# Recommender tower on one core: which couple of fields the first stage looks up by matmul, and which queue loads its tables

## The chip, the cores and the metric

One Trainium2 chip, one core. The metric is the device time of one execution in microseconds (us), as a median of several runs. TensorE is called PE here, VectorE DVE, ScalarE ACT, GpSimd POOL and SyncE SP; a "q" behind an engine's name means its DMA-issuing side. All data are 32-bit floats.

## The reference

```python
e = jnp.stack([tbl_0[ids[:, 0]], ..., tbl_31[ids[:, 31]]], axis=1)   # 1024 x 32 x 64
p, q = e[:, ids_x, :], e[:, ids_y, :]                                # the 496 pairs of fields
z = jnp.einsum('bpj,bpj->bp', jnp.einsum('bpi,pij->bpj', p, w), q)   # one 64x64 matrix a pair
h = jnp.concatenate([z, dense_ctx], axis=1)                          # 496 + 16 features
h = jnp.maximum(h @ W_top1 + b_top1, 0.0)
h = jnp.maximum(h @ W_top2 + b_top2, 0.0)
y = h @ W_top3
```

Each of 1024 samples has 32 embeddings of 64 numbers. For every pair of fields, one embedding goes through a 64x64 matrix and is multiplied element by element with the other, and the sum over 64 gives a feature. Three dense layers follow. Four fields (numbers 0, 1, 2 and 7, `SMALL`) have tables of 1000 rows.

## The kernel before

The batch is cut into five stages of 128, 128, 256, 256 and 256 samples (`STAGES`). Within a stage there are 31 steps (numbered 0 to 30). The 32 fields, put in an order of the kernel's own (`ORDER`), form 16 couples (0 to 15): two fields side by side in 128 partitions.

**How embeddings come in.** POOL gathers 128 rows of a table with one indirect DMA (L377). PE transposes the gathered rows (L601) into one of two banks, `tps` or `zacc`. ACT copies the bank into `xs` (L408), then copies 32-row pieces into `quarters` (L446, eight to sixteen copies) and 64-row pieces into `special` (L426 to L434). Two couples treated so are a *bundle* (in stage 1 four). `BUNDLES` says before which step each bundle is transposed; its entries are (step, first couple, couples). The bundles of stage 0 are called b0 to b7 here, in order: b0 has couples 0 and 1, b1 couples 2 and 3, b2 couples 4 and 5, and so on. During the first bundles the two banks alternate: b0 in `tps`, b1 in `zacc`, b2 in `tps`, b3 in `zacc`.

**The looked-up bundle.** One bundle of stage 0 isn't gathered. Its four fields are the four with small tables, which are loaded whole (four DMAs of 250 KB, L396, 125 partitions of 2 KB each, two on each of the semaphores `tables_loaded[0]` and `tables_loaded[1]`). DVE makes one-hot matrices out of the ids (L489, four instructions), and PE multiplies table by one-hot (L592, 16 matmuls for the first couple, 16 for the second). `LOOKED_UP` names the couples. In the kernel before they are 4 and 5, that is b2.

**Steps.** A step is eight matmuls of embeddings by weights into `pbuf` (L619), a DVE multiply of the result by `quarters` or `special` into `prod` (L516, L530), and later a sum over partitions, a matmul by a window of ones into `zacc` (L651). In stage 0 a step is one unit (one DVE instruction where it uses `quarters`), and `pbuf` has three buffers, so PE can be three units ahead of DVE. Step 0 uses the quarters of b1, steps 1 and 2 those of b2, steps 3 to 5 those of b3, step 6 the specials, steps 7 to 10 the quarters of b4. `SUMS_AT` says after which step which sums are done, in pairs (step, sums done by then). In the last stage POOL adds some of the products up (L384) ahead of the sums.

**Order.** Each engine runs its own list in program order, and semaphores link them. SP issues the loads of weights (L329) and others in the order of its code. `CLOCK_KEPT` gives a number of matmuls of zeros (L577) that PE runs ahead of a bundle. The trace has two rows for each matmul, one for each transpose.

Of the kernel before, what the change touches and what calls it, by code (L numbers as in the profile page):

```python
# [27 lines left out]
MLP_GROUPS = 7  # L28


LOOKED_UP = (4, 5)
SMALL = (0, 1, 2, 7)
OTHERS = [f for f in range(FIELDS) if f not in SMALL]
ORDER = [*OTHERS[:8], *SMALL, *OTHERS[8:]]
K_ROWS, K_TILES = 125, 8

STAGES = ((0, 128), (128, 128), (256, 256), (512, 256), (768, 256))


BUNDLES = (  # L40
# [5 lines left out]
)  # L46

SUMS_AT = (
# [6 lines left out]
)  # L55

FOLDS_AT = (
# [10 lines left out]
    0, 1, 2, 3, 4, 5, 7, 8, 10, 11, 12, 13, 14, 15, 16, 17, 18, 20, 21, 23, 24, 25, 26, 27, 28, 29  # L68
)

CLOCK_KEPT = (24, 4, 0, 0, 0, 0)

MLP_STAGE, MLP_AT = 3, (5, 7, 13, 19, 20, 22, 30)
LAST = len(STAGES) - 1
# [59 lines left out]
def units_before(s, k=0):  # L134

    return sum(STEPS * STEP // parts(t) for t in range(s)) + (k * STEP // parts(s) if k else 0)
# [51 lines left out]
def looked_up(b):  # L188
    _, s, first, _ = ALL_BUNDLES[b]
    return s == 0 and first in LOOKED_UP  # L190

# [28 lines left out]
def build(nc, out, ids, tables, wtiles, wtop1, btop1, wtop2, btop2, wtop3, dense_rows, eye, ones, ones4,  # L220
# [5 lines left out]
    with ctx:  # L226
# [6 lines left out]
        def sem(name):  # L233
            return ctx.enter_context(nc.semaphore(name))
# [28 lines left out]
        def table_at(n):  # L263
            return zs[0:K_ROWS, n // 2, n % 2 * COLS:(n % 2 + 1) * COLS]

        def one_hots(c):
            at = RING - (len(LOOKED_UP) - c) * 2 * K_TILES * P
            return prod[0:K_ROWS, at:at + 2 * K_TILES * P].rearrange("p (f t c) -> p f t c", t=K_TILES, c=P)
# [7 lines left out]
        first_ids_loaded = sem("first_ids_loaded")  # L276
# [6 lines left out]
        gathered = [sem(f"gathered{b}") for b in range(len(ALL_BUNDLES))]  # L283
        weights_loaded = [sem(f"weights_loaded{s}") for s in range(W_RING)]
        some_ids_loaded = sem("some_ids_loaded")
        tables_loaded = [sem(f"tables_loaded{c}") for c in range(len(LOOKED_UP))]
        numbers_loaded = sem("numbers_loaded")
# [25 lines left out]
        def ys(h):  # L313

            return h1s[:, h, 0:P]

        def bank_of(b):

            return zacc if b < BUNDLES_BEFORE_SUMS and b % 2 else tps
# [3 lines left out]
        @block.sync  # L323
        def _(sp):
            def load_weights(b):
                if b >= W_RING:

                    sp.wait_ge(products, units_before(*divmod(b - W_RING + 1, STEPS)))
                sp.dma_start(weights[:, b % W_RING, :], wtiles[b % STEPS]).then_inc(weights_loaded[b % W_RING], 16)  # L329

            sp.dma_start(idx[:, 0:2 * COUPLES], ids[:, 0:2 * COUPLES]).then_inc(first_ids_loaded, 16)
            sp.dma_start(ident[:], eye).then_inc(ident_loaded, 16)
            load_weights(0)
            sp.dma_start(numbers[:], row_numbers).then_inc(numbers_loaded, 16)
            sp.dma_start(some_ids[:, 0:COLS], small_ids.to_broadcast([P, COLS])).then_inc(some_ids_loaded, 16)
            load_weights(1)

            sp.wait_ge(tables_loaded[1], 16 * 2)
            for b in range(2, W_FIRST):
                load_weights(b)  # L340
            sp.wait_ge(gathered[1], 16 * 4)
            sp.dma_start(idx[:, 2 * COUPLES:], ids[:, 2 * COUPLES:]).then_inc(ids_loaded, 16)
            sp.dma_start(window[:], ones).then_inc(windows_loaded, 16)
            sp.dma_start(window4[:], ones4).then_inc(windows_loaded, 16)
            for s in range(len(STAGES)):
                for k in range(STEPS):
                    now = STEPS * s + k
                    for b in range(W_FIRST if now == 0 else now + W_RING - 1, now + W_RING):
                        if b < STEPS * len(STAGES):
                            load_weights(b)  # L350
                    if now == DENSE_LOADED_AT:
                        sp.dma_start(dense[:], dense_rows).then_inc(dense_loaded, 16)
                    if now == MLP_LOADED_AT:
                        for to, of in ((wt1, wtop1), (wt2, wtop2), (wt3, wtop3), (b1, btop1), (b2, btop2)):
                            sp.dma_start(to[:], of).then_inc(mlp_loaded, 16)
            for h in range(HALVES):
                sp.wait_ge(relu_done, MLP_GROUPS * (h + 1))
                sp.dma_start(out[QUAD * h:QUAD * (h + 1), :], ys(h)[0:P:32, :]).then_inc(y_stored, 16)
            sp.wait_ge(y_stored, 16 * HALVES)
# [26 lines left out]

        @block.scalar
        def _(act):
            for c, j in enumerate(LOOKED_UP):
                if c == 0:  # L390

                    act.wait_ge(first_ids_loaded, 16)
                else:
                    act.wait_ge(gathered[0], 16 * 4)
                for f in range(2):
                    act.dma_start(table_at(2 * c + f), tables[2 * j + f].rearrange("(p t) e -> p (t e)", t=K_TILES)  # L396
                                  ).then_inc(tables_loaded[c], 16)

            def copy_bundle(b):
                tps = bank_of(b)  # L400
# [83 lines left out]
        def _(dve):  # L484
            def one_hots_of_couple(c):
                dve.wait_ge(some_ids_loaded, 16)
                for f in range(2):
                    n = 2 * c + f
                    nc.vector.tensor_tensor(  # L489
                        one_hots(c)[:, f, :, :],  # L490
                        some_ids[0:K_ROWS, n * P:(n + 1) * P].rearrange("p (o c) -> p o c", o=1).to_broadcast(
                            [K_ROWS, K_TILES, P]),
                        numbers[0:K_ROWS, :].rearrange("p (t o) -> p t o", o=1).to_broadcast([K_ROWS, K_TILES, P]),
                        ALU.is_equal).then_inc(one_hot, 1)
# [54 lines left out]
            dve.wait_ge(numbers_loaded, 16)  # L549
            for c in range(len(LOOKED_UP)):  # L550
                one_hots_of_couple(c)
# [11 lines left out]
        def _(pe):  # L563
# [9 lines left out]
            def keep_clock(bank, matmuls):  # L573

                pe.wait_ge(zeroed, 1)
                for n in range(matmuls):
                    nc.tensor.matmul(bank[:, 0:P], zeros, zeros, start=True, stop=True)  # L577

            def transpose_bundle(b, groups):
                _, s, first, couples = ALL_BUNDLES[b]  # L580
                bank_is_free(b, groups)
                tps = bank_of(b)
                if b < len(CLOCK_KEPT):
                    keep_clock(tps, CLOCK_KEPT[b])
                if looked_up(b):
                    for j in range(first, first + couples):
                        c = LOOKED_UP.index(j)
                        pe.wait_ge(one_hot, 2 * c + 2)
                        pe.wait_ge(tables_loaded[c], 2 * 16)
                        for t in range(K_TILES):  # L590
                            for f in range(2):
                                done = nc.tensor.matmul(tps[EMBED * f:EMBED * (f + 1), (j - first) * P:(j - first + 1) * P],  # L592
                                                        table_at(2 * c + f)[:, t * EMBED:(t + 1) * EMBED],
                                                        one_hots(c)[:, f, t, :], start=(t == 0), stop=(t == K_TILES - 1))
                    done.then_inc(transposed, 1)
                    return
                start, chunks = first_chunk(s, first), couples * STAGES[s][1] // P
                pe.wait_ge(ident_loaded, 16)
                pe.wait_ge(gathered[b], 16 * 2 * chunks)
                for c in range(chunks):  # L600
                    done = nc.tensor.transpose(tps[:, c * P:(c + 1) * P], rows[:, (start + c) % ROWS_RING, :],  # L601
                                               ident[:])
                done.then_inc(transposed, 1)
# [211 lines left out]
```

## Time and profile before

| what | us |
|---|---|
| median of 3 runs | 422.98 (422.29 to 424.00) |
| the profiled execution, whole | 422.35 |
| its span, first to last instruction | 420.3 |
| PE busy | 405.1 |
| DVE busy | 333.7 |
| POOL busy | 308.4 |
| ACT busy | 183.4 |

The profiled execution is 2.05 us longer than its span, and 0.63 us under the median of the runs. An engine's busy time says how much of the span it had an instruction in work; what ended the waits between says who set the pace there.

### The profile page before, as it was taken

What the parts mean: (1) busy time and instruction counts of PE and PEld (TensorE: products, weight loads), DVE (VectorE), ACT (ScalarE), POOL (GpSimd) and SP (SyncE); (2) the same over time, 40 slices, a digit from 0 to 9 for tenths busy, and PEclk for the clock granted to TensorE, in tenths of its full rate; (3) what the DMA queues carried; (4) which work ended last, traced back from release to release, by engine and by line L of the source; (5) the groups of instructions that cost most, each with busy time, mean ns of one, the idle gap of its engine ahead of it and who ended that gap; (6) DMA issues with size and microseconds to landing.
All of it is one profiled execution on the core that took longest, in us unless ns stands there. A gap on an engine that the chain in (4) does not pass through costs nothing.

```text
span 420.3 us, 11627 instructions
## 1 busy us (share of the span) xinstructions
PE 405.1 (96%) x4822; PEld 298.0 (71%) x4822; DVE 333.7 (79%) x370; ACT 183.4 (44%) x506; POOL 308.4 (73%) x282
## 2 busy tenths in 40 slices
PE   8779998999999999999999999999999999999997
PEld 7668997998887677676765666657666677767542
DVE  1259767689988889999999799949899978999400
ACT  0497557390755365324752145515628454000022
POOL 6777777777777777777777777777777998959400
PEclk9899999999999999999999999999999999999999
DMA  4488666576658444445344354333444423320000
GB/s 144 122 277 277 189 194 201 147 212 204 199 131 269 124 115 129 132 122 126 102 106 121 76 127 100 103 78 103 121 104 102 132 76 101 125 77 2 2 2 0
DMA packets 32843, 53.34 MB, mean 127 GB/s; under 512 B 7644, under 2 KB 7908, under 8 KB 32664
## 3 DMA queue, kind: packets, MB, share of 16 engines
q1 hardware_dynamic: 24208, 43.31, 33.0%
q0 software_dynamic: 8064, 8.27, 10.4%
q10 hardware_dynamic: 520, 1.02, 0.7%
q8 instruction: 39, 0.64, 0.6%
q14 instruction: 12, 0.10, 0.1%
HBM read 52.57 MB, written 0.00 MB: 125 GB/s over the span
## 4 chain that ended last, share of the span: by engine, by line
PE 81%; ACT 9%; issue 3%; DVE 3%; DMA 2%; POOL 1%; ACTq 0%; DVEq 0%
PE pbuf L619 48%; PE zacc L651 19%; ACT quarters L446 5%; PE tps L601 4%; PE pbuf L658 3%; PE tps L658 3%; DVE prod L516 2%; PE tps L664 2%; PE pbuf L664 2%; DVE prod L539 1%; DMA rows<-tbl_d,idx 1%; ACT xs L408 1%; POOL rows L377 1%; DMA idx<-ids_d 0%; ACT L408 0%
## 5 line engine op out<-in xcount | busy, mean ns | idle before, releaser
L377 POOL DMA_INDIRECT rows<-tbl_d,idx x252 | 247.4, 982 | 78.7 <-issue 75.3
L516 DVE TENSOR_TENSOR prod<-pbuf,quarters 128x1024 f32<-128x1024 f32 x224 | 259.2, 1214 | 44.6 <-PE pbuf L619 29.8
L619 PE MATMUL pbuf<-xs,weights 64*128 64x256 f32 (+1 forms) x2480 | 245.4, 346 | 5.0 <-DVE prod L516 2.6
L619 PEld LDWEIGHTS pbuf<-xs,weights 64*128 64x128 f32 x2480 | 198.1, 189 | 48.8 <-issue 28.9
L651 PE MATMUL zacc<-prod,window 128*32 128x256 f32 (+1 forms) x1968 | 91.5, 332 | 2.1 <-ACT zs L452 1.8
L446 ACT ACTIVATE quarters<-tps 32x256 f32<-32x256 f32 (+1 forms) x256 | 86.0, 336 | 2.7
L651 PEld LDWEIGHTS zacc<-prod,window 128*32 128x32 f32 x1968 | 55.7, 110 | 32.3 <-issue 7.6
L384 POOL TENSOR_TENSOR prod<-prod 128x1024 f32<-128x1024 f32 x26 | 60.7, 2363 | 6.9 <-DVE prod L516 6.5
L408 ACT ACTIVATE xs<-tps 128x512 f32<-128x512 f32 (+1 forms) x33 | 18.6, 565 | 81.0 <-PE tps L601 80.8
L539 DVE TENSOR_TENSOR prod<-prod 128x512 f32<-128x512 f32 (+1 forms) x76 | 42.4, 607 | 0.1
L452 ACT ACTIVATE zs<-zacc 128x256 f32<-128x256 f32 (+1 forms) x15 | 5.1, 341 | 77.5 <-PE zacc L651 77.4
L601 PE MATMUL tps<-ident,rows 128*128 128x128 f32 x120 | 20.1, 287 | 2.3 <-DMA rows<-tbl_d,idx 2.3
L530 DVE TENSOR_TENSOR prod<-pbuf,special 128x512 f32<-128x512 f32 (+1 forms) x40 | 21.6, 571 | 0.3 <-PE pbuf L619 0.3
L601 PEld LDWEIGHTS tps<-ident,rows 128*128 128x128 f32 x120 | 12.5, 141 | 11.4 <-issue 10.7
L658 PE MATMUL tps<-zs,wt 128*128 128x512 f32 x32 | 14.8, 604 | 0.0
L658 PE MATMUL pbuf<-zs,wt 128*128 128x512 f32 x32 | 14.2, 598 | 0.0
L530 DVE TENSOR_TENSOR prod<-pbuf,xs 128x512 f32<-128x512 f32 (+1 forms) x20 | 11.4, 572 | 1.5 <-PE pbuf L619 1.5
L545 DVE TENSOR_TENSOR zs<-zacc,dense 128x256 f32<-128x256 f32 (+1 forms) x5 | 1.8, 363 | 12.4 <-PE zacc L651 12.4
L658 PEld LDWEIGHTS pbuf<-zs,wt 128*128 128x128 f32 x32 | 5.9, 190 | 7.4 <-issue 7.4
L460 ACT ACTIVATE h1s<-pbuf,b 128x512 f32<-128x512 f32 x4 | 2.7, 687 | 18.9 <-PE pbuf L658 18.9
L489 DVE TENSOR_TENSOR prod<-wt,numbers 125x1024 f32<-125x1024 int32 x4 | 4.6, 1219 | 7.9 <-DMA wt<-small_ids_d 7.9
L658 PEld LDWEIGHTS tps<-zs,wt 128*128 128x128 f32 x32 | 5.8, 190 | 7.1 <-issue 7.1
(34 smaller groups left out, 125.4 us busy)
## 6 DMA issues: line engine op xcount, KB each, us to landing
weights<-wtiles_d SPq DMA_DIRECT2D x155, 256.0 KB
rows<-tbl_d,idx POOLq DMA_INDIRECT x252, 2.9
wt<-wtop_d SPq DMA_DIRECT2D x1, 1024.0 KB
zs<-tbl_d ACTq DMA_DIRECT2D x4, 250.0 KB
dense<-dense_d SPq DMA_DIRECT2D x1, 512.0 KB, 4.5
wt<-wtop_d SPq DMA_DIRECT2D x1, 512.0 KB
wt<-small_ids_d SPq DMA_DIRECT2D x1, 256.0 KB, 6.2
idx<-ids_d SPq DMA_DIRECT2D x1, 112.0 KB
```

Source lines behind the costliest of these rows:

```text
L377: pool.indirect_dma_start(rows[:, c % ROWS_RING, f * EMBED:(f + 1) * EMBED], None, tables[2 * j + f], bass.IndirectOffsetOnAxis(ap=idx[:, ...
L384: nc.gpsimd.tensor_tensor(both[:, :, 0, :], both[:, :, 0, :], both[:, :, 1, :], ALU.add).then_inc(pool_folded, 1)
L408: nc.scalar.activation(xs[:, slot:slot + couples, 0:cols], of, ACT.Copy).then_inc(x_ready, 1)
L446: done = nc.scalar.activation(quarters[PART * n:PART * (n + 1), number % Q_RING, part, 0:cols], of[at:at + PART, n // 2 * cols:(n // 2 + 1 ...
L516: done = nc.vector.tensor_tensor(to, of, q, ALU.mult)
L530: done = nc.vector.tensor_tensor(to[:, :, h, :], of, q, ALU.mult)
L539: nc.vector.tensor_tensor(both[:, :, 0, :], both[:, :, 0, :], both[:, :, 1, :], ALU.add).then_inc(folded, 1)
L601: done = nc.tensor.transpose(tps[:, c * P:(c + 1) * P], rows[:, (start + c) % ROWS_RING, :], ident[:])
L619: done = nc.tensor.matmul(to[:, n, :], weights[a:a + EMBED, b % W_RING, duo * P:(duo + 1) * P], xs[a:a + EMBED, x_slot(s, i // 2), 0:cols] ...
L651: done = nc.tensor.matmul(zacc[32 * g:32 * (g + 1), 0:cols], ones_at, products_at(s, k, at, 1), start=(n == 0 and part == 0), stop=((n == ...
L658: done = nc.tensor.matmul(bank, wt1[:, kb, m * P:(m + 1) * P], zs[:, kb, h * COLS:(h + 1) * COLS], start=(kb == 0), stop=(kb == BLOCKS - 1))
L664: done = nc.tensor.matmul(bank, wt2[:, kb, m * P:(m + 1) * P], h1s[:, kb, :], start=(kb == 0), stop=(kb == H1 // P - 1))
```

## The change

The couples looked up are 2 and 3 (b1), in place of 4 and 5 (b2). `ORDER` puts the four small tables at couples 2 and 3 accordingly. b1 stands ahead of step 1 in place of step 2. The second pair of table loads moves from ACT's queue to SP's, ahead of the weights of steps 2 to 4, which no longer wait for these tables. The clock-keeping matmuls are 20 ahead of b0 (24 before), none ahead of b1 (4 before), 4 ahead of b2. Two sums move by a step or two.

```diff
-LOOKED_UP = (4, 5)
+LOOKED_UP = (2, 3)
...
-ORDER = [*OTHERS[:8], *SMALL, *OTHERS[8:]]
+ORDER = [*OTHERS[:4], *SMALL, *OTHERS[4:]]
...
-    ((0, 0, 2), (2, 2, 2), (2, 4, 2), (2, 6, 2), (5, 8, 2), (9, 10, 2), (14, 12, 2), (19, 14, 2)),
+    ((0, 0, 2), (1, 2, 2), (2, 4, 2), (3, 6, 2), (5, 8, 2), (9, 10, 2), (14, 12, 2), (19, 14, 2)),
...
-    ((16, 8), (22, 10), (23, 16), (32, 31)),
+    ((16, 8), (22, 9), (24, 16), (32, 31)),
...
-    ((7, 3), (10, 8), (13, 12), (16, 15), (19, 16), (21, 17), (22, 19), (24, 20), (26, 21), (28, 24), (38, 31)),
+    ((7, 3), (10, 8), (13, 12), (16, 15), (19, 16), (21, 17), (22, 19), (24, 20), (26, 22), (28, 24), (38, 31)),
...
-CLOCK_KEPT = (24, 4, 0, 0, 0, 0)
+CLOCK_KEPT = (20, 0, 4, 0, 0, 0)
...
+        def table_of(j, f):
+            return tables[2 * j + f].rearrange("(p t) e -> p (t e)", t=K_TILES)
...
-            sp.wait_ge(tables_loaded[1], 16 * 2)
+            sp.wait_ge(gathered[0], 16 * 4)
+            for f in range(2):
+                sp.dma_start(table_at(2 + f), table_of(LOOKED_UP[1], f)).then_inc(tables_loaded[1], 16)
             for b in range(2, W_FIRST):
                 load_weights(b)
-            sp.wait_ge(gathered[1], 16 * 4)
+            sp.wait_ge(gathered[2], 16 * 4)
...
-            for c, j in enumerate(LOOKED_UP):
-                if c == 0:
-
-                    act.wait_ge(first_ids_loaded, 16)
-                else:
-                    act.wait_ge(gathered[0], 16 * 4)
-                for f in range(2):
-                    act.dma_start(table_at(2 * c + f), tables[2 * j + f].rearrange("(p t) e -> p (t e)", t=K_TILES)
-                                  ).then_inc(tables_loaded[c], 16)
+
+            act.wait_ge(first_ids_loaded, 16)
+            for f in range(2):
+                act.dma_start(table_at(f), table_of(LOOKED_UP[0], f)).then_inc(tables_loaded[0], 16)
```

On PE, at the start of stage 0, the kernel before has this order (L601 a bundle's transposes, L619 the products of a step, L592 the look-up, L577 the matmuls of zeros):

```order
L577 MATMUL tps<-h2s 128x128 x23
L601 MATMUL tps<-ident,rows 128x128 [waits gathered0,ident_loaded]
L619 MATMUL pbuf<-xs,weights 128x128 [waits x_ready,weights_loaded0]
L619 MATMUL pbuf<-xs,weights 128x128 [waits x_ready,weights_loaded1]
L577 MATMUL zacc<-h2s 128x128 [waits zeroed,quarters_copied,x_ready]
L601 MATMUL zacc<-ident,rows 128x128 [waits gathered1,ident_loaded]
L592 MATMUL tps<-prod,zs 64x128 [waits one_hot,zeroed,tables_loaded0,quarters_copied,x_ready]
L592 MATMUL tps<-prod,zs 64x128 [waits tables_loaded1,one_hot]
L601 MATMUL zacc<-ident,rows 128x128 [waits ident_loaded,zeroed,gathered3,quarters_copied,x_ready]
```

Two bundles are in the banks after step 1 there: b1 by transposes, then b2 by look-up. In the changed kernel the same place on PE reads:

```order
L577 MATMUL tps<-h2s 128x128 x19
L601 MATMUL tps<-ident,rows 128x128 [waits gathered0,ident_loaded]
L619 MATMUL pbuf<-xs,weights 128x128 [waits x_ready,weights_loaded0]
L592 MATMUL zacc<-prod,zs 64x128 [waits one_hot,zeroed,tables_loaded0,quarters_copied,x_ready]
L592 MATMUL zacc<-prod,zs 64x128 [waits tables_loaded1,one_hot]
L619 MATMUL pbuf<-xs,weights 128x128 [waits x_ready,weights_loaded1]
L577 MATMUL tps<-h2s 128x128 [waits zeroed,quarters_copied,x_ready]
L601 MATMUL tps<-ident,rows 128x128 [waits gathered2,ident_loaded]
L619 MATMUL pbuf<-xs,weights 128x128 [waits x_ready,weights_loaded2]
L601 MATMUL zacc<-ident,rows 128x128 [waits ident_loaded,zeroed,gathered3,quarters_copied,x_ready]
```

The look-up stands behind step 0, and behind its second half stand step 1, the transposes of b2, step 2 and the transposes of b3.

On ACT, the start of the program before (the table load of L408 is the one for the Copy function):

```order
L396 DMA zs<-tbl_d 125x512 [waits first_ids_loaded]
L396 DMA zs<-tbl_d 125x512
L396 DMA zs<-tbl_d 125x512 [waits gathered0]
L408 ACT_TABLE_LOAD
L408 ACTIVATE xs<-tps 128x2x128 [waits transposed]
```

The same place of the changed kernel:

```order
L397 DMA zs<-tbl_d 125x512 [waits first_ids_loaded]
L397 DMA zs<-tbl_d 125x512
L408 ACT_TABLE_LOAD
L408 ACTIVATE xs<-tps 128x2x128 [waits transposed]
```

The function's table load no longer stands behind a wait for the first gather. On SP, the changed kernel has the two loads here, ahead of three loads of weights:

```order
L332 DMA weights<-wtiles_d 128x512
L343 DMA zs<-tbl_d 125x512 [waits gathered0]
L343 DMA zs<-tbl_d 125x512
L332 DMA weights<-wtiles_d 128x512 x3
L347 DMA idx<-ids_d 128x224 [waits gathered2]
```

In the kernel before the three loads of weights stood at this place behind a wait for `tables_loaded1`.

## Rows read from the trace of the kernel before

**Rows 1.** The page: busy us, share of the span and instructions

```profile
PE 405.1 (96%) x4822; PEld 298.0 (71%) x4822; DVE 333.7 (79%) x370; ACT 183.4 (44%) x506; POOL 308.4 (73%) x282
```

**Rows 2.** The chain that ended last, 18 to 34 us: start, us, what

```profile
18.78 0.23 PE zacc L601 x2
...
19.03 0.38 ACT xs L408
...
22.84 0.38 ACT xs L408
...
26.64 0.38 ACT xs L408
...
29.23 1.23 DVE prod L516
...
30.60 3.42 PE pbuf L619 x48
```

**Rows 3.** Timeline of PE, 0 to 27 us: start, us, what [idle before]

```profile
1.15 8.48 PE L577 MATMUL tps<-h2s 128*128 128x128 f32 x48 [1.15 <-DVE h2s L548]
11.62 0.41 PE L601 MATMUL tps<-ident,rows 128*128 128x128 f32 x2 [1.99 <-DMA rows<-tbl_d,idx]
14.02 3.67 PE L619 MATMUL pbuf<-xs,weights 64*128 64x128 f32 x32 [1.99 <-ACT xs L408]
17.62 1.16 PE L577 MATMUL zacc<-h2s 128*128 128x128 f32 x8
18.61 0.38 PE L601 MATMUL zacc<-ident,rows 128*128 128x128 f32 x2
18.93 3.71 PE L592 MATMUL tps<-prod,zs 125*64 125x128 f32 x64
24.07 0.41 PE L601 MATMUL zacc<-ident,rows 128*128 128x128 f32 x2 [1.43 <-DMA rows<-tbl_d,idx]
24.41 2.06 PE L619 MATMUL pbuf<-xs,weights 64*128 64x128 f32 x32
```

**Rows 4.** Timeline of ACT, SP's queue, DVE and POOL, 8 to 20 us

```profile
11.51 0.66 ACTq L396 DMA_DIRECT2D zs<-tbl_d  x2
12.20 1.28 ACT L408 ACT_TABLE_LOAD   x1 [12.20 <-DMA rows<-tbl_d,idx]
13.49 0.38 ACT L408 ACTIVATE xs<-tps 128x256 f32<-128x256 f32 x1
...
17.93 1.28 SPq L329 DMA_DIRECT2D weights<-wtiles_d  x3
...
8.93 4.63 DVE L489 TENSOR_TENSOR prod<-wt,numbers 125x1024 f32<-125x1024 int32 x4 [7.93 <-DMA wt<-small_ids_d]
...
13.55 0.94 POOL L377 DMA_INDIRECT rows<-tbl_d,idx  x1 [0.30 <-issue]
```

**Rows 5.** Stretches: busy by engine, PE clock, share of the 16 DMA engines, GB/s

```profile
13.00:13.50 0.50, 0.00 (x0) 0.00 (x0) 0.50 (x1) 0.49 (x2) 0.24 (x1) 1.00 0.33 57
...
14.50:15.00 0.50, 0.50 (x8) 0.50 (x7) 0.00 (x0) 0.48 (x3) 0.20 (x1) 0.50 0.92 172
...
17.50:18.00 0.50, 0.50 (x7) 0.38 (x4) 0.00 (x0) 0.00 (x0) 0.50 (x1) 1.00 0.46 82
...
20.00:20.50 0.50, 0.50 (x14) 0.50 (x10) 0.00 (x0) 0.48 (x3) 0.50 (x1) 1.00 1.05 402
```

**Rows 6.** DMA issues: KB of one, us from issue to landing

```profile
dense<-dense_d SPq DMA_DIRECT2D x1, 512.0 KB, 4.5
...
wt<-small_ids_d SPq DMA_DIRECT2D x1, 256.0 KB, 6.2
```

**Rows 7.** Timeline of DVE and PE, 33 to 46 us

```profile
33.96 11.39 DVE L516 TENSOR_TENSOR prod<-pbuf,quarters 128x1024 f32<-128x1024 f32 x10
...
34.32 5.55 PE L619 MATMUL pbuf<-xs,weights 64*128 64x128 f32 x80
```

**Rows 8.** Timeline of POOL and PE, last stage, 370 to 385 us

```profile
370.24 4.70 POOL L384 TENSOR_TENSOR prod<-prod 128x1024 f32<-128x1024 f32 x2 [2.10 <-DVE prod L516]
...
381.95 0.64 PE L651 MATMUL zacc<-prod,window 128*32 128x256 f32 x8
```

## The prediction

> **What bounds the kernel now.** First I read the page's busy times [rows 1]: PE is busy 405.1 of 420.3 us, 96%, and no other engine passes 79%. So PE has 15.2 us that aren't filled, and the question is how many of these lie at the start, where the change is made. Then the chain that ended last [rows 2]: from 19.0 to 29.2 us it does not run on PE but on ACT. ACT copies b1 at 19.03, b2 at 22.84, b3 at 26.64: 3.81 and 3.80 us a bundle, back to back. DVE then starts step 3 at 29.23, because that step needs the quarters of b3, and PE's next products follow at 30.60. Third, the timeline of PE [rows 3]: matmuls of zeros to 9.63, b0's transposes at 11.62 when its gather has landed, products of steps 0 and 1 at 14.02, b1's transposes at 18.61. Last, DVE and PE from 34 us on [rows 7]: DVE runs ten multiplies without a gap (1.14 us each), and PE gives five steps in 5.55 us, 1.11 a step, where it can do a step in 1.03 (two in 2.06, [rows 3]). So DVE paces PE there, and DVE's own start was set by ACT. I call the moment at which ACT begins to copy b1 T. Before, T is 19.03. What moves T moves step 3, the DVE run behind it, and with that all of PE's work: PE has hardly any gap later in which a delay could vanish.
>
> **ACT's table load leaves the path, for nothing.** Before, ACT issues two loads once b0 is gathered (11.51 to 12.17) and only then loads its function table (12.20, 1.28 us), so xs of b0 is copied at 13.49 though PE's transposes ended at 12.03 [rows 3, 4]. In the changed kernel the table load stands behind the first two loads with no wait, and is over before 5 us. The copy should start at about 12.07, 1.4 us earlier, and step 0's products at 12.6 (before, 14.02 came 0.53 after 13.49). This is a real gain of 1.4 us for step 0; whether it is worth anything depends on what T waits for.
>
> **The look-up takes the place of b1's transposes.** Its first half needs the first two one-hots and the tables loaded since the start. DVE made four one-hots from 8.93 in 4.63 us, so all are there at 13.56 [rows 4]. PE does step 0 in 1.03 us at the full 2.4 GHz, or 1.84 at 1.2 GHz (half of 3.67, in a stretch whose granted clock was 0.50, [rows 3, 5]), and is done at 13.6 to 14.4. Half a look-up is 3.71 / 2 = 1.86 us at full clock, at most double at half: the first half ends between 15.5 and 18.1. Then the second half needs the second pair of tables.
>
> **The tables decide.** Before, they were issued at 11.51 and 11.80, and SP, which waited for them, went on at 17.93 [rows 4]: about 6 us for 500 KB, while the DMA engines were hardly used (share 0.33 and 57 GB/s at 13.0 to 13.5, against 1.05 and 402 GB/s at 20.0 to 20.5, [rows 5]). A share near a third fits a transfer that runs on five or so of the 16. The Trainium skill, "DMA: Bandwidth & Descriptors", section "Why a DMA increments its semaphore by 16 and not by 1", states that such a DMA uses the largest number of engines up to 16 that divides the outer dimension, which for 125 partitions is 5; the trace agrees (0.33 is 5.3 of 16). By this rule the queue makes no difference and the landing stays near 17.9; if SP's queue spread them over all engines, the sum would be that of the fast rival below.
>
> From SP the issue is slightly slower: three issues took 1.28 us, 0.43 each, where ACT took 0.66 for two [rows 4]. I add 0.1 and take the landing at 18.0. The bounds: 512 KB on all engines took 4.5 us from its issue [rows 6], which would be 16.4 for the second issue at 11.9; and 256 KB took 6.2 us when other loads were in flight [rows 6]. For two such, one behind the other, I bound the landing at 11.9 + 6.2 + 2.1 = 20.2, where 2.1 us is 250 KB more at about 120 GB/s (a rate between the 57 and the 172 GB/s of [rows 5]). I keep to the row of the very same transfer. The weights of steps 2 to 4 are now issued behind the tables in the same queue, about 5 us earlier than before; they are needed at 22 us and later, and I cost them at nothing.
>
> So the second half runs 18.0 to 19.9, and T is 19.9 against 19.03: **+0.9 us**. The 1.4 us gained by ACT are spent by PE waiting, between the two halves, for the tables. Had the landing been at 17.1, T would be even.
>
> **Behind T.** ACT then needs b2 at T + 3.8 = 23.7. PE does step 1 (1.03), eight rows of zeros (at most 1.16, [rows 3]) and b2's transposes (0.4) from 19.9: ready at 22.5, provided that its gather has landed. It takes the POOL slot that b1's had (last one at 13.55, [rows 4]), which let PE transpose at 18.61 without waiting. b3 is needed at T + 7.6 = 27.5, and was there at 24.07 [rows 3]: 3.4 us of cover. Step 2 is 1.03 us in front of it. So ACT stays back to back, DVE starts step 3 at 30.1 instead of 29.23, and PE's products follow at 31.5 instead of 30.60. Each later bundle has its gather in the same POOL order as before, and PE comes later, not earlier, so no new wait for a gather arises. The delay is carried on by DVE's run without gaps and then by PE.
>
> **Edits costed at nothing.** The four matmuls of zeros fewer at the start: PE ends them about 1 us earlier, at 8.6, and then idles 3 us instead of 1.99 before b0; the price is one of clock only and belongs to the slow rival. Those moved from b1 to b2 lie under ACT's copy. Sum 9 goes from step 22 to step 24, sums 10 to 15 by one step: same matmuls, and PE has no gap to fill or make there. In the last stage one sum (step 21's) goes to after step 26, four matmuls, at about 382 us; POOL's addition for it is done at 374.94 [rows 8], 7 us before. Cover gone, it would cost PE that wait; I see none.
>
> **Sum.** 422.35 + 0.9 = 423.25 for the profiled execution, and in terms of the median, which is 0.63 above it, **423.9 us**. That is +0.2%; what a measurement of this kernel can tell from no change is about 0.5%, 2.1 us. So: no measurable change, with a lean to slower.
>
> **Rivals.** *Slow: PE's clock is at half during the second half of the look-up (15 in 100, with late tables 18).* Before, PE idled 1.99 us, did 0.41 us of transposes, idled another 1.99 us [rows 3], and then got 0.50 (1.2 GHz) from 14.02 until about 17.4; at 17.5 to 18.0 it had 1.00 again [rows 5]. In the changed kernel PE may be idle from 15.5 to 18.0, after 3 us of idleness ahead of b0. If the granted clock is 0.5 at 18.0, the second half costs 1.86 us more, T is 21.8, and the time 423.9 + 1.9 = 425.8. Tables that land at 20.2 give +3.1, 426.1. The Trainium skill, "TensorE: Matmul & The Clock Gate", section "HAM oscillation — how this bites in real kernels", states that waits for DMA between bursts of matmuls put the clock back to half each time; the trace agrees for 14.02, and by that rule alone this rival would be the likeliest. Against it: a fully busy half look-up stands right ahead of the wait, and before, PE sat idle for 1.43 us up to 24.07, and its next 32 rows still took 2.06 us, the fast rate [rows 3]. It decides from a landing or clock that puts T past 21.1.
>
> *Fast: the tables land early, spread over all engines (8 in 100).* Landing at 16.4 gives T = 18.3, -0.7 us, 422.3. Against it stands the share of 0.33. A gain of over 2.1 us would need T below 16.9, so tables at 15; with b3 gathered at 24.07 there would be little more to win even then. I leave 4 in 100 for faster by over 0.5%, mostly for what I don't see.
>
> *Nothing moves (8 in 100).* A delay of 0.9 us is taken up by slack that I overlook: 423.0.
>
> The forecast's own case has 66 in 100. Faster by over 0.5%: 0.04; within: 0.80; slower: 0.16. The range reaches to both rivals' prices: 422.1 to 426.2.
>
> **What would show it.** In the new trace: ACT's table load before 5 us, and its first copy at about 12.1. PE's L592 rows in two pieces, with a gap until about 18.0, ended by the loads of tables. ACT's copy of b1 at 19.9, b2 and b3 3.8 us apart behind it, DVE's step 3 at 30.1. SP's loads of weights right behind its two table loads, near 12.4. I am wrong if the two halves are not split by a wait, if T is under 19.0 or over 21, if the DMA share stays above 0.6 while the tables load with a landing near 16, or if the shift at 30 us is not the shift at the end.

## The result, and the profile after

The changed kernel took 426.64 us (median of 4 runs, 425.93 to 428.92) against 422.93: ratio 1.0089, 95% interval 1.0067 to 1.0110, slower by 0.9%. In a second group, measured on one chip with other kernels, it took 425.43 against 423.35: 1.0055 (1.0038 to 1.0073). The predicted 423.9 lies below both intervals. The first median is also above the upper end of the range, 426.2; the second, 425.43, is inside the range. The profiled execution took 425.93 us with a span of 424.1, 3.8 over the span before.

The page of the profile after, busy times (compare [rows 1]):

```profile
PE 407.3 (96%) x4814; PEld 299.5 (71%) x4814; DVE 333.8 (79%) x370; ACT 183.7 (43%) x506; POOL 308.4 (73%) x282
```

Nothing got busier by 3.8 us: time was lost in waiting and at a slower clock. The chain that ended last, after (start, us, what; compare [rows 2]):

```profile
6.75 5.64 DMA rows<-tbl_d,idx
...
12.79 7.17 DMA zs<-tbl_d
...
20.10 1.98 PE zacc L592 x32
...
22.11 0.38 ACT xs L408
...
28.51 1.24 DVE prod L516
...
29.88 2.08 PE pbuf L619 x16
```

Where ACT stood on the chain from 19.03 on, it now enters at 22.11, behind 7.2 us of waiting for tables. That is T, +3.08. The timeline of the changed kernel, 3 to 38 us (compare [rows 3, 4, 7]):

```profile
3.49 1.28 ACT L408 ACT_TABLE_LOAD   x1 [3.49 <-DMA idx<-ids_d]
...
12.41 0.67 SPq L343 DMA_DIRECT2D zs<-tbl_d  x2
12.53 0.64 PE L601 MATMUL tps<-ident,rows 128*128 128x128 f32 x2 [4.49 <-DMA rows<-tbl_d,idx]
13.13 1.49 SPq L332 DMA_DIRECT2D weights<-wtiles_d  x3
13.21 0.38 ACT L408 ACTIVATE xs<-tps 128x256 f32<-128x256 f32 x1 [8.43 <-PE tps L601]
13.74 2.08 PE L619 MATMUL pbuf<-xs,weights 64*128 64x128 f32 x16 [0.56 <-ACT xs L408]
15.75 3.68 PE L592 MATMUL zacc<-prod,zs 125*64 125x128 f32 x32
20.10 1.97 PE L592 MATMUL zacc<-prod,zs 125*64 125x128 f32 x32 [0.68 <-DMA zs<-tbl_d]
22.11 0.38 ACT L408 ACTIVATE xs<-zacc 128x256 f32<-128x256 f32 x1 [7.22 <-PE zacc L592]
...
29.88 2.08 PE L619 MATMUL pbuf<-xs,weights 64*128 64x128 f32 x16 [2.65 <-DVE prod L516]
31.89 0.69 PE L601 MATMUL tps<-ident,rows 128*128 128x128 f32 x2
32.32 3.54 DVE L516 TENSOR_TENSOR prod<-pbuf,quarters 128x1024 f32<-128x1024 f32 x3 [1.45 <-ACT quarters L446]
...
37.68 11.39 DVE L516 TENSOR_TENSOR prod<-pbuf,quarters 128x1024 f32<-128x1024 f32 x10
```

T's 3.08 us have three parts. b0's gather came at 12.4 instead of 11.5 (+0.9). From the tables' issue to their landing it took 7.6 us (12.41 to 19.96), where it took 6.4 before (11.51 to 17.93): +1.1. Behind the landing there had been 1.1 us to T (17.93 to 19.03), and now there are 2.1, half a look-up: +1.0. Not all of the 1.1 us could have been won back in this execution, though: the first half of the look-up ran at half clock and ended at 19.43, so PE waited only 0.68 us for the tables. DVE's step 3 then started at 32.32 against 29.23, the same +3.1. But DVE's long run started at 37.68 against 33.96, +3.7: another 0.6 us went between the two. The stretches say where (busy by engine, PE clock, DMA share, GB/s; compare [rows 5]):

```profile
16.00:17.00 1.00, 1.00 (x12) 1.00 (x12) 0.00 (x0) 0.00 (x0) 0.82 (x1) 0.50 1.04 350
18.00:19.00 1.00, 1.00 (x13) 1.00 (x10) 0.00 (x0) 0.00 (x0) 0.69 (x2) 0.50 0.98 252
29.64:36.00 6.36, 6.12 (x50) 5.60 (x52) 4.77 (x5) 6.09 (x23) 4.73 (x5) 0.50 0.48 111
```

In the second half of the tables' loading, from about 15 us, the DMA engines are now full (1.04), with weights. Over the whole of it their share is 0.66 (12.80 to 19.96), where it was 0.42 before (11.80 to 17.93). And from 29.64 on PE, which had just idled 2.65 us, runs at 1.2 GHz: step 4's 16 rows take 2.08 us instead of 1.16, and PE no longer keeps ahead of DVE. Behind 40 us nothing new was lost: the first sums begin at 46.91 after and 43.19 before (+3.7), the ones near 70 us at 71.28 and 67.79 (+3.5), and the end is +3.8. These rows of PE's timeline are of the changed kernel:

```profile
46.91 3.70 PE L651 MATMUL zacc<-prod,window 128*32 128x128 f32 x128
71.28 3.70 PE L651 MATMUL zacc<-prod,window 128*32 128x128 f32 x128
```
And these, at the same places, of the kernel before:

```profile
43.19 3.70 PE L651 MATMUL zacc<-prod,window 128*32 128x128 f32 x128
67.79 3.70 PE L651 MATMUL zacc<-prod,window 128*32 128x128 f32 x128
```

### The profile page after: what moved, and what is told of

Its sections match the earlier page's. It is cut to its first block, busy times and chain, and to the rows that moved or that the text cites. A ratio compares the mean times of both kernels' runs of the same rounds, so it can differ in the third digit from the quotient of the medians.

```text
span 424.1 us, 11611 instructions
## 1 busy us (share of the span) xinstructions
PE 407.3 (96%) x4814; PEld 299.5 (71%) x4814; DVE 333.8 (79%) x370; ACT 183.7 (43%) x506; POOL 308.4 (73%) x282
## 4 chain that ended last, share of the span: by engine, by line
PE 82%; DVE 5%; ACT 5%; DMA 3%; issue 3%; POOL 1%; DVEq 0%; SPq 0%
PE pbuf L619 48%; PE zacc L651 19%; PE tps L601 4%; PE pbuf L658 3%; ACT quarters L446 3%; DVE prod L516 3%; PE tps L658 3%; DVE prod L539 2%; PE tps L664 2%; DMA zs<-tbl_d 2%; PE pbuf L664 2%; DMA rows<-tbl_d,idx 1%; POOL rows L382 1%; ACT xs L408 1%; PE zacc L592 0%
## 5 line engine op out<-in xcount | busy, mean ns | idle before, releaser
L619 PE MATMUL pbuf<-xs,weights 64*128 64x256 f32 (+1 forms) x2480 | 246.5, 347 | 5.2 <-DVE prod L516 4.2
L619 PEld LDWEIGHTS pbuf<-xs,weights 64*128 64x128 f32 x2480 | 199.5, 191 | 48.9 <-issue 29.6
L408 ACT ACTIVATE xs<-tps 128x512 f32<-128x512 f32 (+1 forms) x33 | 18.7, 566 | 88.6 <-PE tps L601 88.5
L601 PE MATMUL tps<-ident,rows 128*128 128x128 f32 x122 | 20.9, 292 | 4.5 <-DMA rows<-tbl_d,idx 4.5
L601 PEld LDWEIGHTS tps<-ident,rows 128*128 128x128 f32 x122 | 12.9, 142 | 13.6 <-issue 12.9
L530 DVE TENSOR_TENSOR prod<-pbuf,xs 128x512 f32<-128x512 f32 (+1 forms) x20 | 11.5, 573 | 1.5 <-PE pbuf L619 1.5
L545 DVE TENSOR_TENSOR zs<-zacc,dense 128x256 f32<-128x256 f32 (+1 forms) x5 | 1.8, 363 | 12.4 <-PE zacc L651 12.4
```

The lines of the kernel that those rows point to most:

```text
L408: nc.scalar.activation(xs[:, slot:slot + couples, 0:cols], of, ACT.Copy).then_inc(x_ready, 1)
L530: done = nc.vector.tensor_tensor(to[:, :, h, :], of, q, ALU.mult)
L619: done = nc.tensor.matmul(to[:, n, :], weights[a:a + EMBED, b % W_RING, duo * P:(duo + 1) * P], xs[a:a + EMBED, x_slot(s, i // 2), 0:cols] ...
```

## The experiments

The theory: two separate losses sit on top of the predicted 0.9 us. *Crowding*: the tables are late because three loads of weights run beside them. *Clock*: PE falls to 1.2 GHz in the gaps that the later T opens. The rivals: SP's queue itself is slower; the new order is bad whatever the transfers do; something behind the start, such as the moved sums. All ratios below are against the kernel before on the same chip.

### Crowding

`e1_weights_wait`, the changed kernel with

```diff
                 sp.dma_start(table_at(2 + f), table_of(LOOKED_UP[1], f)).then_inc(tables_loaded[1], 16)
+            sp.wait_ge(tables_loaded[1], 16 * 2)
```

> The changed kernel, but SP waits for the second pair of tables before it issues the weights of steps 2 to 4 (as the kernel before did). Theory 'crowding': in the changed kernel the tables took 7.2 us to land instead of about 6.1, because 768 KB of weights ran beside them; here they land 1.0 to 1.2 us earlier against b0's gather, ACT's copy of b1 (T) and the end move by as much, about 425.5 us. Theory 'the look-up stands too early': the landing is late even alone, T stays above 21 and the time stays within 0.4 us of the changed kernel's 426.6. If the weights of step 2 come late themselves, PE waits for a DMA at about 24 us.

424.39 us, ratio 1.0019 (1.0002 to 1.0036), lower than the 425.5 expected. Timeline of SP, PE and ACT:

```profile
11.55 0.67 SPq L343 DMA_DIRECT2D zs<-tbl_d  x2
...
18.06 1.31 SPq L332 DMA_DIRECT2D weights<-wtiles_d  x3
18.18 1.97 PE L593 MATMUL zacc<-prod,zs 125*64 125x128 f32 x32 [2.47 <-DMA zs<-tbl_d]
20.18 0.38 ACT L409 ACTIVATE xs<-zacc 128x256 f32<-128x256 f32 x1 [6.38 <-PE zacc L593]
...
27.95 2.08 PE L620 MATMUL pbuf<-xs,weights 64*128 64x128 f32 x16 [2.03 <-DVE prod L517]
```

The tables took 6.5 us again (11.55 to 18.06, where SP went on), T was 20.18. Crowding holds; of the 1.93 us by which T is earlier than in the changed kernel's first profile, 0.9 are b0's earlier gather. It is no slower queue either, since this is SP's. The half clock near 30 us is still there: the last row again has 2.08 us for 16. But behind the wait of 2.47 us the second half of the look-up ran at full clock, 1.97 us.

`e2_tables_by_act` takes only the queue part back (ACT issues all tables, SP waits).

> The changed kernel, but all table loads are issued by ACT and SP waits for them, as before the change; couples 2 and 3 stay looked up. 'Crowding' expects what e1 shows (the tables land about 6 us after b0's gather, T near 20.5, 425.5 us), with no difference between the queues. If SP's queue itself is slower than ACT's, this one is faster than e1 by the difference, up to 1 us. ACT's function table is loaded late again, so step 0 starts 1.3 us later; that costs nothing as long as the tables are the last to come.

425.11 us, 1.0043 (1.0026 to 1.0061). The tables landed 6.4 us after b0's gather, as in e1, so the queues are alike. But T was 21.34: ACT's late function table held step 0 until 13.86, and the look-up began late, at half clock, and ran without a wait (stretch, busy by engine, PE clock, DMA share, GB/s):

```profile
16.00:19.00 3.00, 3.00 (x30) 3.00 (x32) 0.00 (x0) 0.00 (x0) 2.38 (x3) 0.50 0.37 84
```

My sentence that the late function table "costs nothing as long as the tables are the last to come" was met by its exception: here the look-up itself came last.

`e3_queue_only` is the kernel before with the new SP and ACT code and couples 4 and 5 looked up.

> The kernel before, with the second pair of tables issued by SP ahead of the weights and nothing else changed; couples 4 and 5 are looked up. The tables may land at 20.0; their look-up is needed only when ACT has copied b1, at 22.8, so late tables cost nothing: 422.9 us, or 422.5 because b1's transposes may start at 18.2 when ACT's function table is loaded early. If crowding also delays b1's gather (18.2 before), T rises with it and the time is 423.5 to 424.5.

425.42 us, 1.0049 (1.0027 to 1.0071), slower than either case expected. Timeline of PE and ACT:

```profile
19.89 0.41 PE L601 MATMUL zacc<-ident,rows 128*128 128x128 f32 x2 [2.31 <-DMA rows<-tbl_d,idx]
...
20.23 5.33 PE L592 MATMUL tps<-prod,zs 125*64 125x128 f32 x64
20.33 0.38 ACT L408 ACTIVATE xs<-zacc 128x256 f32<-128x256 f32 x1 [6.34 <-PE zacc L601]
...
25.61 0.38 ACT L408 ACTIVATE xs<-tps 128x256 f32<-128x256 f32 x1 [1.50 <-PE tps L592]
```

The crowding delays b1's gather too (19.8 for 18.2), T is 20.33; behind the wait of 2.31 us PE is at half clock (granted 0.50 from 20.2 to 23.5), and the look-up takes 5.33 instead of 3.71 us and makes ACT wait 1.50 us. The profiled execution took 427.01 us, 1.6 over the median; 1.31 us of it is a pause of PE in the first sums, near 48 us, for which the trace shows no cause. By the ratio, the queue part alone costs about half a per cent, without any change of couples.

### Clock

`e4_clock_b3`: `CLOCK_KEPT = (20, 0, 4, 14, 0, 0)` in the changed kernel.

> The changed kernel with 14 matmuls of zeros ahead of b3, in a stretch where PE sat idle for 2.65 us. Clock theory: PE's clock stays at 2.4 GHz from 29.6 on, and the 0.6 us lost between ACT's copy of b3 and the start of DVE's long run come back: 426.0 us, mean clock 0.99 or above. If that half clock cost nothing, the time stays at 426.6; if the zeros delay step 3, up to 0.5 us slower.

424.71 us, 1.0031 (1.0014 to 1.0048). The granted clock was 1.00 in the stretch from 29.6 to 36.0 us, where it had been 0.50. That stretch, and T and the first sums in the timelines of ACT and PE:

```profile
29.60:36.00 6.40, 5.25 (x78) 4.54 (x74) 4.95 (x8) 6.12 (x23) 4.72 (x5) 1.00 0.69 189
```
```profile
21.19 0.39 ACT L408 ACTIVATE xs<-zacc 128x256 f32<-128x256 f32 x1 [7.45 <-issue]
```
```profile
45.37 3.70 PE L651 MATMUL zacc<-prod,window 128*32 128x128 f32 x128
```

From T to the first sums it is 24.2 us here, as in the kernel before (19.03 to 43.19), and 24.8 in the changed kernel's first profile (22.11 to 46.91). So that half clock cost 0.6 us.

`e5_changed_again` is the changed kernel unaltered, the control.

> The changed kernel once more, unaltered, to be compared with the others of its group on one chip. In its first profile b0's gather landed at 12.4 us, in the runs since at 11.3 to 11.7; if that was chance, this one has T near 21.2 (b0's gather, then 7.5 us for the crowded tables, 1.9 for half the look-up) and about 425.5 us. If 426.6 us comes again with b0's gather at 11.5, something beyond the start costs 1 us.

425.43 us, 1.0055. b0's gather was at 11.3, so the late one in the first profile isn't a property of the kernel. T was all the same 22.68 and not 21.2, for another reason: the slow rival of the prediction. That the time came out at the expected 425.5 was in part luck. PE's timeline:

```profile
19.14 3.50 PE L592 MATMUL zacc<-prod,zs 125*64 125x128 f32 x32 [2.26 <-DMA zs<-tbl_d]
```

PE had waited 2.26 us for the tables and did the second half at half clock, 3.50 us instead of 1.97. In this execution no half clock followed at 30 us.

`e8_wait_and_clock` has the edits of e1 and e4 together.

> The changed kernel with both repairs, the weights behind a wait for the tables and 14 matmuls of zeros ahead of b3. If crowding (1.1 us) and the half clock near 30 us (0.6 to 1.2 us) are separate terms, this gets both: T at 20.2, mean clock 0.99 or above, about 0.9 to 1.1 us above the kernel before, which is what the prediction gave the changed kernel. If they are one and the same loss, it is no faster than the kernel with the wait alone (1.0 us above in its runs).

423.36 us, 1.0002 (0.9989 to 1.0014). From the control's 1.0055, the wait takes 0.36%, the zeros 0.24%, both 0.53%: two terms that add up. Each difference is uncertain by 0.20 to 0.24% (the two intervals' half-widths, squared and added), and e1 and e4 ran on another chip than the control and e8; so the wait and the two together are clear of noise, and the zeros by themselves are only at its edge. T was 20.15, near the 19.9 predicted for the changed kernel, but the end was no later than before. So the new order of bundles by itself costs nothing that these runs can tell, and that rival is out.

The traces show the clock near 30 us more sharply. The five profiles with 14 zeros ahead of b3 (e4, e8 to e11) keep the full clock from 26 to 36 us. Of the five with the new couples and without these zeros, four fall to half there (the first, e1, e2, e6), all but the control. In three of the four it is 24.8 us from T to the first sums, where it is 24.2 in e2 (half clock until about 33 us only) and in the control: 0.6 us, or 0.15% of the time.

### The moved sums, and how far two profiles of one kernel differ

`e11_old_sums` is the kernel of e8 with `(22, 10), (23, 16)` and `(26, 21)` back in `SUMS_AT`.

> The kernel with both repairs (weights behind a wait, zeros ahead of b3), but with the sums of the two stages at their old steps. That kernel measured no slower than the kernel before, though its T was 1.1 us later. If moving the sums gained that 1 us, this one is at 424.4 us; if the sums are free, as predicted, it is at 423.4 and the explanation lies in the kernel before's own spread.

The edit moves back not two sums but eight, each by a step or two, seven of them in stage 0. 423.70 us, 1.0002 (0.9987 to 1.0017), the ratio of e8; the quotient of the two medians would be 1.0013, which the interval still holds. The sums are free to within about 0.2%, as predicted. `e12_before_again` is the kernel before, unaltered:

> The kernel before once more, unaltered. It shows how T, the clock and the end vary between executions of one kernel: its first profile was of an execution of 422.35 us, 1.0 us below the median of its later runs. If the start explains that, this profile has T later than 19.0 or a half clock at 24 to 31 us; if it has T at 19.0 and a higher time, the difference is behind the start. The ratio should be 1.000.

423.25 us, 1.0003 (0.9987 to 1.0019). Its profile has T at 19.47, not 19.03, and the first sums took 4.06 us where they took 3.70. The timeline of ACT and then that of PE:

```profile
19.47 0.38 ACT L408 ACTIVATE xs<-zacc 128x256 f32<-128x256 f32 x1 [4.27 <-PE zacc L601]
```
```profile
43.63 4.06 PE L651 MATMUL zacc<-prod,window 128*32 128x128 f32 x128
```

So the first profile of before was of a quick execution, by 0.4 us at T and 0.4 us at the sums. What is left of T + 0.7 us in e8 is under the resolution of these runs; that it is fully hidden isn't shown.

### More DMA engines

`e6_changed_spread`, the changed kernel with each table load cut in two (and the waits raised to four loads):

```diff
+        def load_table(queue, n, j, f, loaded):
+            to, of = table_at(n), tables[2 * j + f].rearrange("(p t) e -> p (t e)", t=K_TILES)
+            for a, b in ((0, 112), (112, K_ROWS)):
+                queue.dma_start(to[a:b, :], of[a:b, :]).then_inc(loaded, 16)
```

> The changed kernel with each table load cut into two, 112 partitions and 13, in place of one of 125, so that more DMA engines carry it. If the tables are late because few engines carry them, the DMA share while they load goes from a third to over 0.8, they land near 16 instead of 19 to 20, T falls to about 18, and the time to 422.0 us or less, below the kernel before. If the cause is the order of queues or HBM, the landing stays past 18 and the time above 425.

422.51 us, 0.9991 (0.9975 to 1.0007): 0.6% under the control, but short of the 422.0 or less that was expected. PE's look-up no longer waits for tables; it begins at 13.55 and runs through, at half clock until about 15.7. Timeline of PE and ACT, and the stretches of the same time with PE clock, DMA share and GB/s:

```profile
13.55 4.78 PE L597 MATMUL zacc<-prod,zs 125*64 125x128 f32 x64
...
18.38 0.39 ACT L413 ACTIVATE xs<-zacc 128x256 f32<-128x256 f32 x1 [5.31 <-PE zacc L597]
```
```profile
12.50:13.50 1.00, 1.00 (x11) 0.82 (x8) 0.50 (x1) 0.55 (x2) 0.69 (x2) 0.50 0.70 215
13.50:15.50 2.00, 2.00 (x20) 1.95 (x20) 0.00 (x0) 0.00 (x0) 1.39 (x3) 0.50 0.93 300
```

The weights still run behind the tables, so the share of 0.93 is of both. Here the tables were there before PE asked; in e9, below, it waited for them again. By the Trainium skill ("DMA: Bandwidth & Descriptors", "Why a DMA increments its semaphore by 16 and not by 1") a load of 112 partitions runs on 16 engines, one of 125 on 5. The share agrees, as far as the weights let one see it. The cleaner sign is in the next run, where no weights run beside the tables.

`e7_before_spread` is the kernel before with the same cut.

> The kernel before with the same cut of all its table loads. Its T is set by b1's gather (landed 18.2), not by tables. If the crowded engines also hold back the gathers, b0's and b1's gathers land 1 to 2 us earlier and the time is 421.5 to 422.5; if gathers are paced by POOL alone, it stays at 423.2.

423.52 us, 0.9996 (0.9981 to 1.0012): nothing. The second pair of tables landed 4.0 us after its issue, where it had taken 6.4 (11.51 to 17.93), and the DMA share meanwhile was 0.85, where it had been about a third ([rows 5], 13.0 to 13.5). Timeline of ACT's and SP's queues, and stretches:

```profile
10.01 1.62 ACTq L269 DMA_DIRECT2D zs<-tbl_d  x4
...
14.03 1.29 SPq L334 DMA_DIRECT2D weights<-wtiles_d  x3
```
```profile
11.50:12.00 0.50, 0.00 (x0) 0.00 (x0) 0.50 (x1) 0.34 (x1) 0.30 (x1) 1.00 0.85 307
12.50:13.00 0.50, 0.00 (x0) 0.00 (x0) 0.00 (x0) 0.49 (x2) 0.50 (x1) 0.50 0.84 311
```

b0's and b1's gathers did land 1.5 and 1.7 us earlier, at 10.0 and 16.4, but T was 19.61, since steps 0 and 1, at half clock, and the zeros kept PE until then. The expectation had the gathers right and missed what came last next.

`e9_spread_clock` is e6 with `CLOCK_KEPT = (28, 0, 4, 14, 0, 0)`, `e10_spread_b3` with `(20, 0, 4, 14, 0, 0)`.

> The changed kernel with tables spread over more DMA engines, 28 matmuls of zeros at the start in place of 20 and 14 ahead of b3: the start without the two losses found so far. PE should stay at 2.4 GHz from about 7 us on, the look-up takes 3.7 us in place of 4.5, T is near 17.4 (18.4 before these zeros), DVE's step 3 starts near 27.7 and the time is 421.3 to 421.8 us, faster than the kernel before by 1.5 to 2 us. If what is won at the start is given back further on, it stays at 422.5.

> As the one with spread tables, with 14 matmuls of zeros ahead of b3 and 20 at the start as in the changed kernel. The clock of 26 to 33 us is held, that of the look-up is left to what the 20 give. Clock theory: T stays near 18.4 and the time is 0.5 to 1.0 us under the 422.5 of the spread kernel without them; if only T counts, 422.5.

e9: 422.00 us, 0.9967 (0.9955 to 0.9980), the only kernel that is clearly faster than before, but by 1.2 to 1.4 us, not the 1.5 to 2 expected. e10: 422.18, 0.9983 (0.9966 to 0.9999), only 0.08% under e6, which is within noise; the 0.5 to 1.0 us that its expectation gave the zeros aren't shown. e9's mean granted clock was 1.00; its T was 17.85 and not 17.4, because PE waited for the tables once more, which landed 5.5 us after their issue with the weights behind them:

```profile
15.85 1.97 PE L597 MATMUL zacc<-prod,zs 125*64 125x128 f32 x32 [1.51 <-DMA zs<-tbl_d]
```

e10's profile had full clock in the look-up with the same 20 zeros as e6, and the tables in time: T was 15.69, where 18.4 was expected. Yet it ended no earlier (span 420.1, e9 419.7): PE then waited for gathers, behind 40 us for 2.2 us in all (e9: 0.3), and before that as its timeline shows:

```profile
26.18 0.41 PE L606 MATMUL tps<-ident,rows 128*128 128x128 f32 x2 [1.51 <-DMA rows<-tbl_d,idx]
31.62 0.41 PE L606 MATMUL zacc<-ident,rows 128*128 128x128 f32 x2 [0.93 <-DMA rows<-tbl_d,idx]
37.73 0.41 PE L606 MATMUL tps<-ident,rows 128*128 128x128 f32 x2 [0.90 <-DMA rows<-tbl_d,idx]
```

POOL's gathers are next in line: in these two executions a T of 15.69 won nothing over one of 17.85.

## Why the prediction was wrong

- **What bounds the start: right.** T moved by 3.08 us, DVE's step 3 by 3.09; ACT's copies stayed 3.8 us apart (22.11, 25.91).
- **The tables decide T: right.** Step 0 began at once behind its copy, the first half of the look-up ended before the tables came, and PE waited for them. The first half ended at 19.43 in the first profile, later than the 18.1 given as the latest, since b0's gather came 0.9 us late and the half look-up ran at half clock.
- **The step that failed: "take the landing at 18.0", with the weights in the same queue "at nothing".** I asked when those weights would be needed, not what they take from the transfer ahead of them. They cost 1.1 us (7.6 for 6.4 us; 6.5 with the weights held back in e1, and 7.7 again in the control), 0.36% of the time. I kept "to the row of the very same transfer", but that row was measured with a DMA share of 0.42, and the change itself makes it 0.66. That a transfer issued first in a queue is safe from what follows was my assumption; it isn't.
- **The second failure: the clock.** I priced half clock only for the look-up and at 15 in 100. It fell there in the control (1.5 us) and at 29.6 us in the first profile (0.6 us); neither of the two profiled executions of the changed kernel escaped both. The gap of 2.65 us that a later T opens ahead of step 4 wasn't in my account. The zeros gave back 0.24%, at the edge of noise; the traces put the part near 30 us at 0.15%. The rule of the Trainium skill that I cited ("TensorE: Matmul & The Clock Gate", on waits for DMA between bursts) spoke for this, and I gave it too little weight. It doesn't hold each time here, and the waits in its example are longer: behind 2.26 us in the control the clock was half, behind 2.47 us in e1 it was full.
- **The sum for the first profile.** Predicted +0.9 us, found +3.6 (425.93 for 422.35). What it lacked is the weights' 1.1 us, the half clock near 30 us with 0.6, and 0.9 from b0's late gather in this execution, which nothing could foretell. Two of the named signs of being wrong came: T over 21, and a shift at 30 us (3.1) that isn't the shift at the end (3.8).
- **The predicted 0.9 us** (half a look-up behind the landing) is the +1.0 found in T, and e8, which is the change without the weights' crowding and with the clock held near 30 us, has T at 20.15. Its measured time is +0.02% (-0.11 to +0.14%), under the +0.2% given, though its T was 0.7 to 1.1 us later than in the two profiles of the kernel before. That a later T costs as much at the end isn't shown for so small a delay.
- **Edits at nothing:** the sums were free within what e11 can tell. For the four zeros fewer at the start it isn't shown: in both profiles of the changed kernel PE had half clock from 12.6 and 12.1 on, about when it did b0's transposes, but e1 and e10 with the same 20 zeros had full clock there.
- **Open:** why the first set gave 1.0089 and the second 1.0055. Part of it shows in the mean granted clock: it was 0.983 or 0.984 in all four executions of the first set, and 0.984 in three of the control's six (425.5 to 426.7 us), 0.988 to 0.992 in the others (425.0 to 425.3 us). The late gather of b0 explains 0.9 us of one execution only.

## What to carry to other kernels

The duration of a transfer read from a trace holds for the traffic that ran beside it. When a change moves other loads next to it, price the crowding, even for loads that stand behind it in its queue. When the critical transfer is late, look at the DMA share while it runs alone: here a third meant that it ran on few engines, and cutting its outer dimension took 6.4 us down to 4.0 and the changed kernel down by 0.64%, where holding back the weights gave 0.36%. And PE's waits of 2.0 to 2.7 us were followed by bursts at half clock in most of the executions profiled here, not in all; matmuls of zeros in such a gap (e4, e8 to e11) kept the full clock each time, which was worth 0.6 us.

## What was not expected of the hardware

Tables on more engines also let the indirect gathers land earlier: b0's at 10.8, 10.0, 10.2 and 9.5 us in the four spread kernels, 11.3 to 12.4 in all others, though POOL issued b0's last one at 6.5 to 6.8 us in all of them. Why isn't shown. The crowding showed on gathers as well: with tables in one piece, the second gathered bundle landed at 19.6 to 20.4 us with the weights beside it and at 17.9 to 18.2 without; with the tables cut it landed at 16.4 to 17.8.
